# V of three key groups, and half of the products with V, moved from the middle of an attention and FFN kernel to between its later FFN products

## What was changed

V of groups 2, 3 and 4 is no longer projected beside their K. Group 2's four tiles go into the steps of the exponentials, those of groups 3 and 4 behind every second late pair from pair 20 on (A `PV_AFTER` entry counts pairs from pair 20). The products of p with V start later: two in the last steps of the exponentials, two behind pairs 16 and 17, four behind pairs 31, 33, 39 and 41. For that all eight p16 are kept. V keeps a PSUM bank of its own, so the rings of scores and of late pairs shrink from 5 to 4 and from 6 to 5 banks. The early pairs move up by one place or more, and pairs 16 to 19 stand behind all exponentials. On ScalarE the early drains of groups 3 and 4 come ahead of the copies of their second two tiles.

```diff
-S_RING = 5
-PV_LAG = 4
+S_RING = 4
-F_RING = 6
+F_RING = 5
+PV_AFTER = (11, 13, 19, 21)
...
-        p16 = sb("p16", [P, P_RING, 2, 2, OWN], F16)
+        p16 = sb("p16", [P, KP, 2, 2, OWN], F16)
...
-        ffn_ps = (bank[3], bank[4], bank[0], bank[1], bank[2], bank[5])
+        ffn_ps = (bank[0], bank[1], bank[2], bank[4], bank[5])
... GpSimd, exponentials
-                if kp >= P_RING:
-                    pool.wait_ge(s["pv_product"], kp - P_RING + 1)
... ScalarE, middle
-                if c == 4:
-                    drain_early(3)
-                xn_hi_group(c, 2, 4)
                 if c == 3:
                     act.wait_ge(s["scales_ready"], 1)
                     drain_early(0)
                 if c == 4:
+                    drain_early(3)
                     drain_early(4)
+                xn_hi_group(c, 2, 4)
...
-                store_v(c - 1)
+                if c == 2:
+                    store_v(1)
                 store_k_hi(c)
...
-            store_v(NG - 1)
... ScalarE, exponentials and after
-                if kp >= KP - 3:
-                    drain_early(EARLY + kp - (KP - 3))
+                if kp == 6:
+                    store_v(2)
...
-            drain_early(AHEAD - 1)
+            for pair in range(EARLY, AHEAD):
+                drain_early(pair)
...
+                    if n == 8 and u == MAIN + 1:
+                        store_v(4)
+                    if n == 8 and u == MAIN + 2:
+                        o_hi()
...
                 if u == MAIN:
-                    o_hi()
+                    store_v(3)
... VectorE, middle
+            accumulate_early(1)
             reduce_scores(1)
-            accumulate_early(1)
-            split_v(2)
             accumulate_early(2)
+            xn_lo(4, 0, 2)
             reduce_scores(2)
-            xn_lo(4)
             accumulate_early(5)
-            split_v(3)
+            xn_lo(4, 2, 4)
...
-            split_v(4)
... VectorE, exponentials and late pairs
+                if kp == 7:
+                    split_v(2)
...
-                    if u == MAIN and n == 5:
+                    if u == MAIN + 2 and n == 4:
                         normalise_o()
...
                     if u == MAIN + 1 and n == 0:
+                        split_v(3)
+                    if u == MAIN + 1 and n == 8:
+                        split_v(4)
+                    if u == MAIN + 2 and n == 8:
                         split_o()
... TensorE, middle
-                if c == 4:
-                    early_product(3)
-                project_v(c - 1, behind[:len(behind) // 2])
+                if c == 2:
+                    project_v(c - 1, behind[:len(behind) // 2])
                 if c == 3:
                     early_product(0)
+                    early_product(1)
                 if c == 4:
                     early_product(4)
+                    early_product(5)
                 for t in ahead[at_once:]:
                     transpose_xn(t)
-                project_v(c - 1, behind[len(behind) // 2:])
...
-            project_v(NG - 1, tiles_of(NG - 1)[:2])
-            early_product(7)
+            early_product(8)
+            early_product(9)
             max_scores(NG - 1)
-            early_product(8)
-            project_v(NG - 1, tiles_of(NG - 1)[2:])
-            early_product(9)
+            early_product(10)
... TensorE, products with V
-                    pe.wait_ge(s["v_lo_ready"], NG)
+                pe.wait_ge(s["v_lo_ready"], group_of(2 * kp + 1) + 1)
... TensorE, exponentials and late pairs
-                if kp < 3:
-                    early_product(13 + kp)
-                if kp >= KP - 3:
-                    early_product(EARLY + kp - (KP - 3))
-                if kp == PV_LAG:
+                if kp < 2:
+                    early_product(14 + kp)
+                elif kp < 6:
+                    project_v(2, tiles_of(2)[kp - 2:kp - 1])
+                else:
+                    weighted_values(kp - 6)
+                if kp == 4:
                     spread_wo_absmax()
-                if kp >= PV_LAG:
-                    weighted_values(kp - PV_LAG)
-
-            made = 2 * AHEAD
-            for kp in range(KP - PV_LAG, KP):
-                weighted_values(kp)
-                if kp == KP - PV_LAG:
-                    early_product(AHEAD - 1)
-                if kp < KP - 1:
-                    ffn_product(FFN_ITEMS[made])
-                    ffn_product(FFN_ITEMS[made + 1])
-                    made += 2
-            for n, item in enumerate(FFN_ITEMS):
-                if n >= made:
+
+            for pair in range(EARLY, AHEAD):
+                early_product(pair)
+                if pair < EARLY + 2:
+                    weighted_values(2 + pair - EARLY)
+
+            for pair in range(AHEAD, len(FFN_ITEMS) // 2):
+                for item in early(pair):
                     ffn_product(item)
-                if n == 2 * AHEAD + 17:
+                at = pair - AHEAD
+                if at % 2 == 0 and at < 16:
+                    c = 3 + at // 8
+                    project_v(c, tiles_of(c)[at // 2 % 4:at // 2 % 4 + 1])
+                if at in PV_AFTER:
+                    weighted_values(4 + PV_AFTER.index(at))
+                if at == 26:
                     transpose_o()
-                if n == 2 * AHEAD + 27:
+                if at == 33:
                     attention_out()
```

More of the change, by code:

```diff
@@ L219, in build @@
         k_ps, v_ps, max_ps, q_ps = bank[2], bank[3], bank[4:6], bank[6]
-        score_ps, o_ps, tail_ps = bank[0:S_RING], bank[6], bank[7]
+        score_ps, o_ps, tail_ps = (bank[0], bank[1], bank[2], bank[4]), bank[6], bank[7]
         turned_ps, spread_ps = bank[5][:, 0:P], bank[5][:, P:P + 4]
-        ffn_ps = (bank[3], bank[4], bank[0], bank[1], bank[2], bank[5])
+        ffn_ps = (bank[0], bank[1], bank[2], bank[4], bank[5])
         names = """weights_landed weights_rest_landed wo_landed scales_landed residual_landed gate_landed up_landed gate_rest_landed up_rest_landed
@@ L416, in _ @@
                 pool.wait_ge(s["exp_done"], kp + 1)
-                if kp >= P_RING:
-                    pool.wait_ge(s["pv_product"], kp - P_RING + 1)
-                nc.gpsimd.tensor_scalar(p16[:, kp % P_RING, 0], p32[:, kp % P_RING], 1.0, 0.0,
+                nc.gpsimd.tensor_scalar(p16[:, kp, 0], p32[:, kp % P_RING], 1.0, 0.0,
                                         ALU.mult, ALU.add).then_inc(s["p_hi_ready"], 1)
@@ L853, in _ @@
                                  ).then_inc(s["wo_absmax_ready"], 1)
+            accumulate_early(9)
             reduce_scores(4)
@@ L882, in wo_lo @@
                                                ALU.mult, ALU.subtract).then_inc(s["wo_ready"], 1)
-            accumulate_early(9)
             accumulate_early(10)
             make_h(0)
-            split_v(4)
             for kp in range(KP):
@@ L891, in _ @@
                 dve.wait_ge(s["p_hi_ready"], kp + 1)
-                nc.vector.tensor_tensor(p16[:, kp % P_RING, 1], p32[:, kp % P_RING],
-                                        p16[:, kp % P_RING, 0], ALU.subtract
+                nc.vector.tensor_tensor(p16[:, kp, 1], p32[:, kp % P_RING],
+                                        p16[:, kp, 0], ALU.subtract
                                         ).then_inc(s["p_lo_ready"], 1)
@@ L897, in _ @@
                     nc.vector.reduce_max(wo_max[:], turned_ps[0:1, :], AX_X).then_inc(s["wo_max_ready"], 1)
-                if kp == 3:
+                if kp == 4:
                     fit_wo()
@@ L1141, in _ @@
                     transpose_xn(t)
-                if c == 4:
-                    early_product(3)
-                project_v(c - 1, behind[:len(behind) // 2])
+                if c == 2:
+                    project_v(c - 1, behind[:len(behind) // 2])
                 if c == 3:
                     early_product(0)
+                    early_product(1)
                 if c == 4:
                     early_product(4)
+                    early_product(5)
                 for t in ahead[at_once:]:
                     transpose_xn(t)
-                project_v(c - 1, behind[len(behind) // 2:])
                 if c == 2:
+                    project_v(c - 1, behind[len(behind) // 2:])
                     max_scores(0)
[L1154 to L1158, removed]
                 if c == 3:
@@ L1162, in _ @@
                     early_product(6)
+                project_k(c)
+                if c == 3:
+                    early_product(3)
+                if c == 4:
+                    early_product(7)
                 max_scores(c - 1)
-            project_v(NG - 1, tiles_of(NG - 1)[:2])
-            early_product(7)
+            early_product(8)
+            early_product(9)
             max_scores(NG - 1)
-            early_product(8)
-            project_v(NG - 1, tiles_of(NG - 1)[2:])
-            early_product(9)
+            early_product(10)
             def scores(kp):
@@ L1176, in scores @@
```

(38 more changed lines are left out.)

## What the kernel has to compute

```python
xn = _layernorm(x)                       # x: 1 x 2048 x 512, float32
# attention with one head of 128
qkv = einsum('bsc,cf->bsf', xn, Wqkv) + bqkv          # Wqkv: 512 x 384
attn = softmax(einsum('bqd,bkd->bqk', q, k) / sqrt(128))
s = einsum('bqd,dc->bqc', einsum('bqk,bkd->bqd', attn, v), Wo) + bo
# FFN, weights int4 with one scale for each 128 inputs, inner size 1792
Wg, Wu, Wd = dequant(gate_q, gate_s), dequant(up_q, up_s), dequant(down_q, down_s)
ffn = (silu(xn @ Wg.T) * (xn @ Wu.T)) @ Wd.T
out = x + s * silu(ffn)
```

## Where the time went without the edit

| what | value |
|---|---|
| time, median of 3 runs | 129.54 us (128.97 to 134.98) |
| time of the profiled execution | 127.9 us |
| span of its slowest core, core 2 | 126.1 us (cores 124.2 to 126.1) |
| busy: PE | 99.7 us, 79% |
| busy: DVE | 103.1 us, 82% |
| busy: ACT | 78.8 us, 62% |
| busy: POOL | 79.9 us, 63% |

### Profiler output for the unedited kernel

One profiled execution on the slowest core, in us unless ns is written; L12 is line 12 of the kernel. 1 busy time (PEld: TensorE's weight loads), 2 busy tenths in 40 slices (PEclk: granted clock), 3 DMA queues, 4 the chain that ended last, 5 costly groups with the idle time before them and its releaser, 6 DMA issues. The chain is left out here.

```text
span 126.1 us, 2809 instructions; the slowest of 8 cores (124.2 to 126.1 us)
## 1 busy us (share of the span) xinstructions
PE 99.7 (79%) x984; PEld 83.1 (66%) x984; DVE 103.1 (82%) x222; ACT 78.8 (62%) x164; POOL 79.9 (63%) x88
## 2 busy tenths in 40 slices
PE   6969479759899999999799998889959598634300
PEld 6969359659398598689589797768838476512200
DVE  0258999995898686599579789988899999999882
ACT  4000856376378377369995777979969597647830
POOL 6001899599439234070489969965959699687680
PEclk9999968977999999999999999999999999999985
DMA  2989999999999999950000000000000000000004
GB/s 38 230 270 310 344 315 280 187 177 161 165 151 164 183 192 175 171 119 0 0 0 5 0 0 5 0 0 3 0 0 5 0 3 0 5 0 0 0 3 166
DMA packets 6318, 12.07 MB, mean 96 GB/s; under 512 B 288, under 2 KB 2976, under 8 KB 6176
## 3 DMA queue, kind: packets, MB, share of 16 engines
q0 software_dynamic: 2256, 5.51, 27.6%
q1 hardware_dynamic: 3632, 6.03, 16.2%
q10 hardware_dynamic: 416, 0.35, 1.1%
HBM read 16.87 MB, written 0.52 MB: 138 GB/s over the span
## 5 line engine op out<-in xcount | busy, mean ns | idle before, releaser
L374 POOL TENSOR_TENSOR ysum<-ysum,y_part 128x1024 f32<-128x1024 f32 (+1 forms) x13 | 27.1, 2082 | 2.8 <-ACT y_part L523 1.9
L1112 PE MATMUL bank<-xnT,gate 128*128 128x256 f16 x112 | 21.4, 272 | 5.5 <-DVE u L758 4.6
L758 DVE SCALAR_TENSOR_TENSOR g<-bank,gate_dq,g 128x256 f32<-128x256 f32 x36 | 17.2, 477 | 5.5 <-PE bank L1112 3.6
L1112 PE MATMUL bank<-xnT,up 128*128 128x256 f16 x112 | 21.4, 272 | 0.0
L523 ACT ACTIVATE y_part<-bank,down_dq 128x256 f32<-128x256 f32 x44 | 18.0, 478 | 2.6 <-PE bank L1112 2.5
L1112 PE MATMUL bank<-h,down 128*128 128x256 f16 x112 | 16.0, 272 | 4.5 <-DVE u L758 2.0
L758 DVE SCALAR_TENSOR_TENSOR u<-bank,up_dq,u 128x256 f32<-128x256 f32 x36 | 17.0, 473 | 0.0
L1112 PEld LDWEIGHTS bank<-xnT,gate 128*128 128x128 f16 x112 | 10.1, 98 | 8.7 <-DVE u L758 5.9
L1018 PE MATMUL bank<-xnT,wqkv 128*128 128x256 f16 (+1 forms) x72 | 14.0, 350 | 2.1 <-DVE xnT L707 2.1
L1112 PEld LDWEIGHTS bank<-h,down 128*128 128x128 f16 x112 | 10.4, 97 | 7.4 <-DVE u L758 2.9
L352 POOL TENSOR_TENSOR x_mul<-var_eps,minus_half 128x4 f32<-128x4 f32 (+1 forms) x5 | 4.9, 984 | 14.7 <-DVE minus_mean L697 14.7
(11 more groups left out here) (124 smaller groups left out, 218.5 us busy)
## 6 DMA issues: line engine op xcount, KB each, us to landing
x_rows<-x SPq DMA_DIRECT2D x3, 1024.0 KB, 14.6
down<-down_q POOLq DMA_DIRECT2D x1, 1792.0 KB, 36.7
gate<-gate_q POOLq DMA_DIRECT2D x1, 1280.0 KB, 20.3
up<-up_q POOLq DMA_DIRECT2D x1, 1280.0 KB, 27.2
x_rows<-x SPq DMA_DIRECT2D x2, 512.0 KB, 8.7
wqkv<-wqkv SPq DMA_DIRECT2D x2, 384.0 KB, 5.9
x_res<-xT SPq DMA_DIRECT2D x1, 512.0 KB, 17.1
gate<-gate_q POOLq DMA_DIRECT2D x1, 512.0 KB, 11.5
```

What stands on the lines that cost most here:

```text
L374: nc.gpsimd.tensor_tensor(ysum[:, js[0]:], ysum[:, js[0]:], y_part[:, tile % Y_RING, js[0]:], ALU.add).then_inc(s["y_added"], 1)
L758: nc.vector.scalar_tensor_tensor(dst, ffn_out(item), scale, dst, ALU.mult, ALU.add).then_inc(s["dve_drained"], 1)
L1112: last = nc.tensor.matmul(ffn_out(item), w, moving, start=(part == 0), stop=(part == 1))
```

## Timing with the edit

Run time went up by 9.6%.

The changed kernel takes 141.52 us (median; 141.22 to 141.83) against 129.25 us before: the ratio is 1.0962, 95% interval 1.0911 to 1.1014, so 12.4 us slower (0.0962 x 129.25). The slowest core of its profiled execution, core 6, spans 139.3 us, the others 134.2 to 137.4 us.

What follows compares the result with a forecast made beforehand. The middle was held by chain transposes, copy and subtract (gain 0.5 us), then TensorE's queue to pair 41 (4.4 us later), then VectorE, with O adding 1.3 us; between 4 and 6, taken as 4.5: 134.0 us, range 129.0 to 137.0.

Steps and rivals of the forecast that it cites:

- the direction: Whole kernel: slower by over 2% given 0.67, within 2% 0.18, faster by over 2% 0.15.
- its sum up to pair 41: Late pairs on TensorE: from about 74.2 us, 19.0 us of queued work, so pair 41 starts at 93.2, before 88.81.
- the start of the late queue: End of exponentials: splits of p and V (0.7 us each) end at about 74.2 us; only then TensorE goes on.
- the V products in the middle filled a wait: Middle, 36 to 57 us: of 8.1 us of V leaving, only group 4's two halves stood behind the last chain.
- The rival in which all of V comes off: Middle: TensorE alone paces it, all 8.1 us come off, time 126.5 us; faster by over 2% was given 0.15.
- the middle's small gain: Middle, 36 to 57 us: V leaving, set against ScalarE's earlier drains, was given a gain of 0.5 us.
- ScalarE's drains ahead of its copies: Middle: draining pairs 0, 3 and 4 before second copies of groups 3 and 4 delays K by 1 to 2 us.
- its wait for products with V: Exponential stage: GpSimd no longer waits 1.22 us, so its last p ends near 72.8 us instead of 74.5.
- the queue from there to pair 41: TensorE behind the split: 24 pairs of 0.43 us, eight V tiles and five products with V, together 19.0 us.
- the work is moved to where it has no gaps: Late pairs: TensorE is dense from 85 to 90 us, and the moved work lands there.
- the eight late V tiles: TensorE's queue up to pair 41: eight V tiles counted within its 19.0 us, with an estimate of 0.67 us each.
- the end: From pair 41 VectorE is the bound: the 4.4 us delay passes on, normalising and splitting O (1.3 us) add to it.

## Afterwards

### Why the prediction had the direction right and the size wrong

The prediction said 134.0 us (129.0 to 137.0), slower by 4.5; the kernel takes 141.52 us, slower by 12.4 (ratio 1.0962, 1.0911 to 1.1014). The step that failed is its sum up to pair 41, the late pair from which VectorE was to set the pace. It had TensorE start that pair at 93.2 us, 4.4 us later than before; on the slowest core it started at 101.5 us, 12.7 us later. Of the 8.3 us missing, 4.2 are the start of the late queue (the products from the third product with V to pair 41) and 4.1 its length.

**Main cause.** V of the three groups was taken out of a middle that gets hardly shorter without it, and put where TensorE, which works through one list in order, otherwise has no gaps and must wait for VectorE's late splits of V. With all of V back in the middle the kernel takes 132.2 us (ratio 1.0287): 8.7 of the 12.4 us. The largest single part is one wait: the third product of p with V needs the split of group 2's V, which VectorE makes only behind its last low part of p. TensorE stands 2.9 us there, with everything behind it, and five of the eight cores come out of it at a low granted clock (0.79 from 76 to 84 us; 1.00 on the other three). From the last low part of p to VectorE's first late accumulation it takes 6.8 us on those five, 5.2 us on the three. With this wait taken away, by moving the third and fourth products with V five and six pairs on, the kernel takes 137.1 us (ratio 1.0643), 4.1 us back. A second wait of the same kind, V of group 4 behind the split of group 3, costs another 1.8 us (with both gone 135.4 us, ratio 1.0502). From there to all of V in the middle (and those two products with V at their earlier places) are another 2.8 us: V as plain work in a list without gaps. So 4.1 + 1.8 + 2.8 = 8.7, and 3.7 us are left.

**Right: the V products in the middle filled a wait.** The prediction read that K of group 3 waits for VectorE's subtraction, so that most of the 8.1 us of V could not come off. In the changed kernel the first exponential comes 30.7 us behind K of group 2 on the six cores that keep the full clock; with all of V back and the rest as changed it is 31.1 us on six cores and 31.6 on two. So 0.4 of the 8.1 us came off. Before, TensorE was busy 5.00 of 5 us from 36 to 41 us; without V it is busy 2.93 us. The rival in which all of V comes off and the time is 126.5 us fell with that. The Trainium skill, page "Perfetto Trace Analysis", section "Identifying the Most-Contended Engine", says that the busy share of matmuls is not a good measure of how close TensorE is to its roofline, because pipelined instructions look smaller in the trace. No run here bears on that reason; what the row of 5.00 out of 5 us hid here was a wait that filler work covered.

**Wrong: the middle's small gain (0.5 us).** The first exponential came 1.2 us later by the median of the cores, and 2.2 us later on the slowest (62.59 to 64.75 us). Counted from K of group 2 it is 30.3 us before on all cores, and 30.7 on the six cores at full clock: K of group 4 comes 1.6 us later, inside the 1 to 2 us that the prediction gave for ScalarE's drains ahead of its copies, and 1.3 us come off behind it. The drains are not shown to be the reason: with the copies ahead of the drains again, alone, only 0.3 us of it came back, and the time stayed (141.2 us, ratio 1.0985). What the prediction did not have at all is TensorE's clock: on two of eight cores, the slowest among them, K of group 3 took 4.4 and 4.45 us for 2.75, on the slowest at a granted clock of 0.66 from 41 to 46 us, and the first exponential came 32.3 and 32.4 us behind K of group 2. In the traces of the kernels that left V of group 2 out of the middle two to four cores did so, in those that had it there none. The Trainium skill, page "TensorE: Matmul & The Clock Gate", section "Part 1: The HAM clock gate", says that the default state is the throttled one at 1.2 GHz and that activity releases the throttle. The trace agrees as far as it goes: the products ran at the low level behind a stretch in which TensorE was busy 2.93 of 5 us, and 4.45 is 1.6 times 2.75, with a part of them at either level; but six cores with stretches like it kept the full clock.

**Wrong: the start of the late queue (the split of group 2's V, forecast to end at 74.2 us).** It ended at 78.4 us on the slowest core. Of these 4.2 us, 2.6 are the later first exponential (62.1 by the prediction, 64.75 measured). GpSimd lost its wait for products with V (1.22 us), but got waits for exponentials instead (0.88 and 0.54 us), so that from the first exponential to the last p it took 11.9 us, as before (62.59 to 74.53; 64.75 to 76.63): 1.2 us. The last 0.4 us are VectorE's split of Wo, which stands ahead of its last low part of p and ended later than the last p.

**Right in kind, too small: the queue from there to pair 41 (19.0 us).** It took 23.1 us (78.4 to 101.5). The prediction summed products at the full clock only. The wait for group 3's split was left out (1.9 us), and the low clock behind the first wait made one product with V and the pairs 18 to 20 about 1.7 us longer: 1.18 for 0.69, 1.70 for 0.87 and 0.76 for 0.43 us, by distances of starts. The remaining 0.5 us are rounded prices of the products and small gaps.

**Right: "the work is moved to where it has no gaps".** With both waits gone, and all products still late, TensorE is busy 8.00 of 8 us from 84 to 92 us on every core and VectorE waits for it. From the first exponential to the h of tiles 6, 7 that kernel takes 33.8 us; with all of V in the middle it is 30.0 us on the three cores at full clock, before 28.5. The prediction priced the eight late V tiles at 5.4 us; by these traces V costs 3.8 us there without any wait, by the times 2.8 us; the five other cores of the kernel with V back take 31.6 us there, at a low clock.

**Too large, and not added up: the end.** The prediction let the 4.4 us at pair 41 pass to the end and 1.3 us for O come on top, which makes 5.7; it took 4.5. On the slowest cores the delay grew by only 0.5 us behind pair 41, from 12.7 to 13.2 us of span.

**Open in part.** 3.7 us remain with all V back in the middle. By medians 0.9 us are there at the first exponential, 0.4 us come up to the last low part of p, and 1.9 us between the h of tiles 4, 5 and of tiles 6, 7, where three of the late products with V stand. The traces divide this last part: the stretch takes 6.5 us before, and with all V back 7.5 us on three cores and 9.2 us on five, the slowest among them. On all eight TensorE had waited 2.05 us for GpSimd's low part of h ahead of it; the five ran the products behind it at a low granted clock (0.65 from 86 to 90 us on the slowest, 1.00 on a core that kept it). So 1.7 us there are the clock, and 1.1 us are left for the late products or the smaller rings. Putting the pairs 16 to 18 back into the exponential steps shortened that wait to 1.4 us or less, but four of eight cores still lost the clock, and the time was no better (133.7 us, ratio 1.0332). Whether the rest is the late products with V and O or the smaller rings was not tried.

### What to carry to other kernels

A full TensorE row does not say what its work costs: look at when the operation behind it could have started at the earliest. If a semaphore would have held it anyway, the work in front of it is nearly free, and moving it gains little: here 0.4 of 8.1 us. When work moves to a later place, follow every semaphore that it brings into the in-order list, and ask what stands behind each wait: here a wait for a split of 0.74 us at the end of VectorE's list cost 4.1 us. And look at the granted clock of every core behind each new gap of TensorE, not at one core or the mean.

### What the runs showed of the hardware

Taking work away from TensorE slowed what stayed, on some cores. K of group 3, twelve products of 512 columns, took 2.75 us on every core of the kernel before and of the three kernels that had V of group 2 in the middle. In the four that had not, it took 4.0 to 5.3 us in 13 of 32 traces of a core, and 2.8 us in the others, with the same list; in the changed kernel TensorE had stood 0.9 and 1.1 us just ahead of it on all cores. Since the slowest core sets the time, two slow cores are enough. The same holds for one long wait: behind 2.86 us five of eight cores showed a low clock, behind the later one of 1.86 us none (1.00 from 84 to 110 us).

VectorE's low part of p (128 x 512, both inputs in SBUF) took 0.68 us alone, and 2.84 us while GpSimd added two tiles of y; VectorE's accumulations of 128 x 256, which read PSUM and SBUF, kept their 0.47 us in the same stretch. In the changed kernel those additions come later and the last low part of p took 0.68 us again, a gain that the wait behind it hid.
